# Pieces of the shared weights, an early first shared pair, a later fold and a reordered expert loop

### What is the reference?

```python
x = x + _L0_xattn_ref(_layernorm(x), ctx, ctx)      # 16 heads of 16, softmax over 128 rows of the same block
x = x + _L0_ffn_ref(_layernorm(x), ...)
x = x + _L1_xattn_ref(_layernorm(x), ctx, ...)
x = x + _L1_ffn_ref(_layernorm(x), ...)             # W_exp, butterfly, gelu, butterfly, W_con

def _L0_ffn_ref(x, Wr, rb, W1, W2, W3, Ws1, Ws2, Ws3):      # E = 8 experts, K = 2, hidden 512
    logits = jnp.einsum('bsd,de->bse', x, Wr) * SCALE
    _, idx = jax.lax.top_k(logits + rb, K)
    w = jax.nn.softmax(jnp.take_along_axis(logits, idx, axis=-1), axis=-1)
    w_full = jnp.sum(jax.nn.one_hot(idx, E) * w[..., None], axis=-2)
    h = jnp.einsum('bsd,edh->bseh', x, W1) * jax.nn.silu(jnp.einsum('bsd,edh->bseh', x, W3))
    out = jnp.einsum('bsed,bse->bsd', jnp.einsum('bseh,ehd->bsed', h, W2), w_full)
    hs = jnp.einsum('bsd,dh->bsh', x, Ws1) * jax.nn.silu(jnp.einsum('bsd,dh->bsh', x, Ws3))
    return out + jnp.einsum('bsh,hd->bsd', hs, Ws2)
```

### Which lines change?

The shared experts' three weight matrices are loaded and split in twelve pieces over twelve tiles of the attention; the up products of the first pair of blocks run in the last steps of the attention, in its score banks, and the routing chain is spread over more pairs. The turned rows `hr` have four buffers. In the routed experts the gate product stands ahead of the previous tile's transposes (and the silu ahead of the copy), the matrices of the second layer are loaded in pieces between GpSimd's butterfly steps, the fold and the late maximum stand at later tiles, and the gated rows of the DMA-turned tiles lie in PSUM.

```diff
-        hr = per("hr", [P, 2, 2, C, P], F16)
+        hr = per("hr", [P, 4, 2, C, P], F16)
...
+        def shared_up(pe, rows, h):
+
+            for kind, bank in ((0, G[h]), (1, U[h])):
+                for i in range(2):
+                    b = (2 * h + i) * P
+                    for j, (wp, xp) in enumerate(PARTS):
+                        for c in range(C):
+                            last = nc.tensor.matmul(bank[:, i, :], wsm[:, kind, wp, c * HS + b:c * HS + b + P],
+                                                    rows[:, :, xp, c, :], start=j == 0 and c == 0,
+                                                    stop=j == 2 and c == C - 1)
+            return last
...
-                        if 0 <= t - (NB - 6) < 3:
-                            i = t - (NB - 6)
-                            act.wait_ge(s_ws, 48)
-                            A.mul(wsm[:, i, HI, :], stage[:, i, :], WS).then_inc(s_wsh, 1)
+                        if 0 <= t - 16 < PIECES:
+                            i, cols = (t - 16) // 4, slice(t % 4 * D, (t % 4 + 1) * D)
+                            act.wait_ge(s_ws, 16 * PIECES)
+                            A.mul(wsm[:, i, HI, cols], stage[:, i, cols], WS).then_inc(s_wsh, 1)
+                        if t == NB - 1:
+                            A.activation(spare[:, 2, 1:2], ident[0:1, 0:1], ACT.Silu)
...
                         scores_turned(t + 1, 1)
+                        if t == NB - 1:
+                            pe.wait_ge(s_hq, 32)
+                            pe.wait_ge(s_ws, 17 * PIECES)
+                            pe.wait_ge(s_mx, 2 * NB)
+                            shared_up(pe, hq, 0).then_inc(s_up, 1)
+                        if t == NB:
+                            pe.wait_ge(s_exp, 2 * NB)
+                            shared_up(pe, hq, 1).then_inc(s_up, 1)
                         router(t - 3)
...
+                    mul(0, 0)
+                    mul(0, 1)
+                    rest(0, 0)
+                    rest(0, 1)
                     choose_first()
-                    for t in range(NP + 1):
+                    for t in range(1, NP + 1):
                         mul(t, 0)
                         rest(t, 0)
-                        if t == 0:
-                            choose_second()
                         mul(t, 1)
                         rest(t, 1)
-                        if t == 0:
-                            gates()
                         if t == 1:
+                            choose_second()
+                        if t == 2:
                             count()
                         add(t - 1, 0)
                         add(t - 1, 1)
-                        if t == 1:
+                        if t == 2:
                             place()
-                        if t == 2:
+                        if t == 3:
+                            gates()
+                        if t == 6:
                             shares()
                             experts()
...
-            FOLD_UP, FOLD_DN, LATE = 34, 46, 60
+            FOLD_UP, FOLD_DN, LATE = 41, 54, 66
...
-                        inner_rows(t - 1)
                         if t < NE:
                             pe.wait_ge(*rows_in(t))
                             if t >= 2:
                                 pe.wait_ge(s_sl4, t - 1)
                             product(Ge[t % 2][:, :], rows_at(t), 0, e, C, H).then_inc(s_g, 1)
+                        inner_rows(t - 1)
...
+                            if by_dma(t):
+                                dve.wait_ge(s_hl4, BASE_L + t)
+                            STT(he_at(t), Ue[t % 2][:, :], ES / (XS * WS), sg4[:, t % 2, :],
                                 ALU.mult, ALU.mult).then_inc(s_he, 1)
...
-                    pool.dma_start(wut[:, :, 0:D], WexpT.rearrange("(c p) d -> p c d", p=P)).then_inc(s_bl, 16)
...
+                    def matrices(n):
+
+                        if n % 2 == 1 and n // 2 < 6:
+                            to, a = BIGS[n // 4]
+                            r = a.shape[0] // P // 2
+                            o = n // 2 % 2 * r
+                            pool.dma_start(to[:, o:o + r, :], a[o * P:(o + r) * P, :].rearrange("(c p) d -> p c d", p=P)
+                                           ).then_inc(s_bl, 16)
...
-                    pool.wait_ge(s_bl, 16 * 11)
...
                     for n, (w, s, j) in enumerate(plan):
                         st = 2 ** s
+                        if n == len(plan) - 1:
+                            pool.wait_ge(s_bl, 16 * 14)
...
                         if n + 2 < len(plan):
                             load(n + 2)
+                        matrices(n)
```

More of the change, by code:

```diff
@@ L11 @@
 AX = mybir.AxisListType
-MASK_AT, GATE_AT, SLOTS_AT, ROUTED_AT = 16, 22, 42, 48
+MASK_AT, SLOTS_AT, GATE_AT, ROUTED_AT = 16, 36, 42, 48
 P = 128
@@ L141, in build_program @@
         s_hq = sem("s_hq")
+        s_up = sem("s_up")
+        PIECES = 12
+        HP2 = NH // C // 2
+        S = shared.enter_context(nc.psum_tensor("S", [P, 2, HP2, P], F32))
+        ST = shared.enter_context(nc.psum_tensor("ST", [P, 2, HP2, P], F32))
+        G, U = [[b[:, k, :, :].rearrange("p (i a) n -> p i (a n)", i=2) for b in (S, ST)] for k in range(2)]
+        def shared_up(pe, rows, h):
[8 more added lines that the diff above has]
+            return last
         s_first = sems("s_first", 2)
@@ L173, in build_program @@
             identb = sb("identb", [P, P], BF16)
-            self_ = sb("self", [P, HP2, P])
+            self_ = stage[:, 3, 0:HP2 * P].rearrange("p (j n) -> p j n", j=HP2)
             selb = sb("selb", [P, HP2, P], BF16)
-            S = ps_("S", [P, 2, HP2, P])
-            ST = ps_("ST", [P, 2, HP2, P])
             O = ps_("O", [P, HP2, P])
@@ L219, in turn, with shared_weights @@
                                                    ).then_inc(s_kT[t % 2], 16)
[L221 to L225, removed]
+                    def shared_weights(k):
+                        if 0 <= k < PIECES:
+                            w, q = (Ws3, Ws1, Ws2)[k // 4], k % 4
+                            c, o = divmod(q * D, w.shape[1])
+                            sp.dma_start(stage[:, k // 4, q * D:(q + 1) * D], w[c * P:(c + 1) * P, o:o + D]
+                                         ).then_inc(s_ws, 16)
                     def fill(t):
@@ L239, in turn_rows @@
                             sp.wait_ge(s_h1l, t + 1)
[L240 to L244, removed]
+                            if t >= 4:
+                                sp.wait_ge(s_h1Tst[t % 4], 16 * (t // 4))
+                                sp.wait_ge(s_lg, t - 3)
+                            sp.dma_start_transpose(hr[:, t % 4, :, :, :].rearrange("p l c n -> p (l c) n"), h1_at(t)
+                                                   ).then_inc(s_h1t[t % 4], 16)
                     def store_h1T(t):
                         if 0 <= t < NB - 1:
-                            sp.wait_ge(s_h1t[t % 2], 16 * (t // 2 + 1))
-                            sp.dma_start(h1T_d[t, :, :], hr[:, t % 2, :, :, :]).then_inc(s_h1Tst[t % 2], 16)
+                            sp.wait_ge(s_h1t[t % 4], 16 * (t // 4 + 1))
+                            sp.dma_start(h1T_d[t, :, :], hr[:, t % 4, :, :, :]).then_inc(s_h1Tst[t % 4], 16)
                     for t in range(0, 6, 2):
@@ L272, in _ @@
                                          h1T_d[0:2, :, :].rearrange("t p n -> p t n")).then_inc(s_hq, 16)
+                        if t == 19:
+                            for j in range(2):
+                                sp.wait_ge(s_x1st[j], 16)
                             sp.dma_start(xq[:, :, :], x1_d[0:2, :, :].rearrange("t p n -> p t n")).then_inc(s_hq, 16)
@@ L442, in selector, with shared_weights @@
                         V.tensor_copy(selb[:, :, :], self_[:, :, :]).then_inc(s_kf, 1)
[L444 to L448, removed]
+                    def shared_weights(k):
+                        if 0 <= k < PIECES:
+                            i, cols = k // 4, slice(k % 4 * D, (k % 4 + 1) * D)
+                            dve.wait_ge(s_wsh, k + 1)
+                            V.scalar_tensor_tensor(wsm[:, i, LO, cols], stage[:, i, cols], WS, wsm[:, i, HI, cols],
+                                                   ALU.mult, ALU.subtract).then_inc(s_ws, 1)
                     input_stats(0)
@@ L622, in router @@
                                 for c in range(C):
-                                    last = MM(Ml, hr[:, t % 2, xp, c, :], wrp[:, wp, c, :], start=i == 0 and c == 0,
+                                    last = MM(Ml, hr[:, t % 4, xp, c, :], wrp[:, wp, c, :], start=i == 0 and c == 0,
                                               stop=i == 2 and c == C - 1)
@@ L670, in build_program @@
             ao = sb("ao", [P, 2, 2, D])
-            U = [ph.enter_context(nc.psum_tensor(f"U{i}", [P, 2, 2 * P], F32)) for i in range(2)]
```

(76 more changed lines are left out.)

37 lines of the change are left out of this document (14 added, 23 removed).

### Where does the old version spend its time?

How to read it: one execution, slowest core, us unless ns; L and a number is a source line. 1 busy time by engine, 2 the same in 40 slices (tenths; PEclk the granted TensorE clock), 3 DMA queues, 4 the chain that set the end, 5 groups by cost and what they waited for, 6 DMA issues and landing times. The chain is left out here.

```text
span 1037.1 us, 25471 instructions
## 1 busy us (share of the span) xinstructions
PE 936.4 (90%) x8820; PEld 723.3 (70%) x8820; DVE 670.9 (65%) x1547; ACT 515.7 (50%) x1005; POOL 568.4 (55%) x715
## 2 busy tenths in 40 slices
PE   4878888758999879999799999959999999999998
PEld 3656666547888646666465655538989988899897
DVE  5978999857777424444344555468999965666554
ACT  3867889723555312222213233235445447767674
POOL 6867888403776349999999970156556301100000
PEclk9988999989999999999989999969999999999999
DMA  5677998676999495875437565634544302111110
GB/s 122 142 209 193 199 180 181 136 253 227 353 333 320 104 198 162 230 184 169 127 77 128 122 127 122 130 93 124 156 139 141 99 31 82 42 51 52 41 52 32
DMA packets 218674, 152.01 MB, mean 147 GB/s; under 512 B 138848, under 2 KB 202688, under 8 KB 216768
## 3 DMA queue, kind: packets, MB, share of 16 engines
q1 hardware_dynamic: 209328, 115.80, 44.9%
q0 software_dynamic: 9232, 34.67, 10.6%
HBM read 70.72 MB, written 48.10 MB: 115 GB/s over the span
## 5 line engine op out<-in xcount | busy, mean ns | idle before, releaser
L1203 DVE SCALAR_TENSOR_TENSOR he<-Ue,sg 128x512 f32<-128x512 f32 x71 | 49.1, 691 | 105.2 <-PE Ue L1102 51.7
L1102 PE MATMUL Ge<-wm,xT 128*128 x414 | 102.4, 384 | 5.5 <-DMA xT<-xs_d 4.5
L1102 PE MATMUL Ye<-wm,hT 128*128 x852 | 106.3, 275 | 0.4 <-DMA hT<-hs 0.2
L1102 PE MATMUL Ue<-wm,xT 128*128 x414 | 101.6, 382 | 0.0
L1102 PEld LDWEIGHTS Ye<-wm,hT 128*128 128x128 f16 x852 | 83.7, 99 | 25.5 <-issue 1.8
L1953 ACT ACTIVATE gf<-H,bup,wdesc 128x256 f32<-128x256 f32 x128 | 71.9, 564 | 53.4 <-DVE g L1926 33.1
L1982 PE MATMUL H<-T6s,wm 128*128 128x256 f16 x768 | 94.0, 273 | 2.9 <-PEq L1390 1.6
L1994 PE MATMUL Y<-wm,g 128*128 128x256 f16 x768 | 93.8, 273 | 0.8 <-DVE g L1926 0.7
L1168 ACT ACTIVATE sg<-Ge 128x512 f32<-128x512 f32 x71 | 42.4, 597 | 103.1 <-PE Ge L1102 103.1
L1423 POOL DMA_INDIRECT yg<-ys_d,slot x64 | 66.4, 1037 | 46.0 <-DMA ys_d<-ye 28.7
L405 DVE TENSOR_REDUCE nmx<-S 128x8 bf16<-128x1024 f32 x64 | 78.0, 1219 | 19.9 <-PE S L562 19.3
(11 more groups left out here) (290 smaller groups left out, 2338.8 us busy)
## 6 DMA issues: line engine op xcount, KB each, us to landing
stage<-in_L_ffn_W_dram SPq DMA_DIRECT2D x24, 512.0 KB, 7.2
xs_d<-zeros SPq DMA_DIRECT2D x36, 256.0 KB, 3.7
ys_d<-ye SPq DMA_DIRECT2D x71, 128.0 KB, 2.0
bw<-in_L_ffn_up_weights_dram POOLq DMA_DIRECT2D x7, 1024.0 KB, 6.4
bw<-_L_ffn_down_weights_dram POOLq DMA_DIRECT2D x7, 1024.0 KB, 5.7
xb<-in_x_dram SPq DMA_DIRECT2D x16, 256.0 KB, 3.6
cb<-in_ctx_dram SPq DMA_DIRECT2D x16, 256.0 KB, 3.6
x_d<-x SPq DMA_DIRECT2D x32, 128.0 KB, 3.4
```

What stands on the lines that cost most here:

```text
L1102: last = nc.tensor.matmul(bank, left[:, xp, c, :], wm[:, kind, bass.ds(e, 1), wp, c * width:(c + 1) * width], start=i == 0 and c == 0, sto ...
L1203: STT(he[:, t % 2, :], Ue[t % 2][:, :], ES / (XS * WS), sg4[:, t % 2, :], ALU.mult, ALU.mult).then_inc(s_he, 1)
```

### How long did it take before?

| | before |
|---|---|
| median of 3 runs | 1039.39 us (1037.69 to 1040.61) |
| profiled execution, own time | 1038.94 us |
| its span | 1037.1 us |
| PE busy | 936.4 us (90%) |
| DVE, ACT, POOL busy | 670.9, 515.7, 568.4 us |
| first shared up product | 215.59 us into the span |
| first routed expert product | 355.23 us into the span |
| wait for the last `ys_d` store, first gather | 682.14 us into the span |

### Faster or slower?

Faster: a run takes 2.5% less time than it did.

The changed kernel takes 1013.42 us (median, 1013.06 to 1014.61) against 1038.7 us for the kernel before: a ratio of 0.9754, 95% interval 0.9732 to 0.9776. The profiled execution took 1013.06 us, its span is 1011.1 us.

The account below looks back on a forecast made before the run. The prediction took the tensor engine to bound the kernel wherever the change acts, so only its gaps could be won. Gains at the seam and in the routed experts, less conversion costs, summed to about 25 us: 1015 us, range 1006 to 1026.

Parts of the forecast that it names:

- The fold's wait: Routed experts: the fold's 6.62 us wait for bdiag goes, with about 3 us of slow clock behind it: 9.5 us.
- The loads at the stage's start: Routed experts: the 4.48 us wait for xT goes, and the next two products' 2.27 and 2.39 us become 1.46: 6 us.
- The earlier start of GpSimd: Routed experts: GpSimd starts without waiting for the matrices' loads, some 20 us earlier, helping remove the wait for bdiag.
- The gate product first: Routed experts: putting the gate product ahead of the turned rows takes away two waits of 0.85 us: 1.7 us.
- The late maximum: Before the gather: ending later costs nothing while GpSimd's 28.7 us wait covers six tiles of 3.9 us; overrun contributes to about 1044 us.
- The second pair's start: Seam between first attention and shared experts: the second pair needs only its rows, starts near 218.5 instead of 223.96 us: 5.5 us.
- The waits on `hf`: Shared experts: waits of 1.94 us and about 5 us come from the top-2 chain; spreading it gives back some 4 us.
- The small conversions: First layer: twelve small conversions cost ACT and DVE more fixed time than three large ones: a loss of 1 to 2 us.

Follow-up runs that it names:

- the idle products: The changed kernel with 16 idle products (128x256) on TensorE in the gap before the second pair: 1010.66 us, ratio 0.9718 (0.9689 to 0.9747).

### Why was the prediction right: 1015 us forecast, 1013.4 us measured?

**The main cause.** Three quarters of the gain are the routed experts: with their changes alone on the kernel before, the time fell from 1039.9 to 1021.1 us, and the stage from 325.7 to 305.6 us. It was bound by TensorE with a few long gaps, and the change closed those gaps. The forecast gave the stage 17.2 us; in the changed kernel it gave 19.8. By the rows its waits and the slow products behind them come to 18.5 us (10.6, 6.2 and 1.7, below); the last 1.3 us are not traced.

**The fold's wait: right.** TensorE waited 6.62 us for GpSimd's butterfly matrix before folding it and then ran slowly; 9.5 us were forecast. The rows come to 10.6 us: the wait, and 4.0 us by which the fold and the two products behind it (3.57, 2.72 and 2.44 us) are longer than at the full clock (1.84, 1.47 and 1.46). Moving only the fold and the maximum to later tiles shortened the stage by 9.4 us, in a profile whose wait for `xT` happened to be 2.6 us longer, and the time to 1028.6 us.

**The loads at the stage's start: right.** The wait of 4.48 us for the turned rows `xT` and the slow products behind it were put at 6 us; by the rows they are 6.2. With the loads in pieces alone that wait went, the fold's fell from 6.6 to 3.4 us, and the stage was 11.2 us shorter. It overlaps with the later fold: 9.4, 11.2 and, for the gate product's place, 2.9 us add to more than 19.8, because two changes remove the same 3 us. The forecast counted the fold's wait once, for both together. The earlier start of GpSimd, put at some 20 us, was 21.6 us, but only 9.5 us of it were left when the butterfly matrix was ready; the later tile was needed to close the gap.

**The gate product first: too small to tell from the time.** 1.7 us were forecast. Alone it left the time as it was (ratio 1.0004); the two waits of 0.85 us are gone from the trace. The gated rows in PSUM did nothing: without them the kernel took 1013.3 us.

**The late maximum: right.** It moved by six tiles; GpSimd's wait for the last store before the gather fell from 28.7 to 6.1 us. At this 3.8 us for each tile, two more tiles would have used it up; that is an estimate, and no such kernel was run.

**The second pair's start: right in the sum, in part by luck.** With the first pair's products moved into the attention's last steps, 5.5 us were forecast; the second pair began 6.74 us earlier. But 3.0 of these came because the shared block itself began earlier, where the forecast had put a cost. From the block's start the pair came 4.69 us later instead of 8.41, which is 3.7 us: the term was 1.8 us too large. That part repeats: 8.40 to 8.41 us in five profiles of the old first layer, 4.68 to 4.80 in eight of the new one that load the pair's rows in the block. No run takes the early products back alone, so their worth in time is not shown by itself.

**The waits on `hf`: the step that failed.** Spreading the routing chain, which stood on DVE between TensorE's products, was to give back some 4 us of waits for the gated rows `hf`. From the second pair to the routed experts the time fell by only 0.3 us (131.3 to 131.0), and to 129.5 us in the shortest of five profiles with the spread chain. First, the waits on `hf` behind the pair's start fell by 1.6 us only, from 4.1 to 2.5; the waits for DVE's sums fell by 1.3 us beside them. Second, the slow clock behind a gap was put at nothing: before, the first pair's products paid for it; now the second pair's do, 8.0 us for both halves (217.22 to 225.24) where the next pair takes 5.2, and these 2.8 us took back what the waits had given. (In six other profiles with the pair's rows loaded in the block it took 6.5 to 7.8 us, so this price is 1.3 to 2.8 us.) Third, spreading the chain was no gain against leaving it in one piece behind the first pair: so placed, the stretch took 128.7 and 128.8 us in two profiles and the waits on `hf` were 1.8 and 1.1 us shorter. The kernel then took 1011.3 us, which is lower, but the intervals overlap.

**The small conversions: wrong sign for the first layer as a whole.** Splitting the shared weights in twelve small pieces was put at 1 to 2 us of cost; the attention came out 3.0 us shorter. The cost is real and larger than forecast: a middle tile takes 5.55 us on DVE, which has no gap, and 5.89 us with a piece, some 3.4 us over ten tiles. Up to the last score maximum it is met by shorter delays in the first half: tile 17 began 3.0 us earlier on average (118.7 us in five profiles of the old first layer, 115.7 in four of the new), and the last maximum at 199.5 and 199.3 us. What is left is the drain behind it, 14.3 to 14.4 us in five profiles of the new one against 16.4 to 16.8 in five of the old, where two of the three conversions of 1.22 us had stood. With DVE's pieces put late again it took 17.9 us, which fits; but four buffers for the turned rows instead of two came with the change, and no run takes them back alone. So the drain's 2 us are shown, their cause is argued, and the start of the shared block, 213.6 to 218.7 us in the five profiles and 212.5 to 215.1 in the four, is uncertain by as much. That the loads in pieces gave something is not shown: with three large loads again the time was the same, 1013.7 us.

So the total held because the terms that were read from single waits of a bound engine (6.6, 4.5 us) came true with their slow clock, and because the other errors cancelled by luck: against a sum of about 25 us the routed experts gave 2.6 us more and the attention some 4.5 us more, the second pair 1.8 us less, the waits behind it 3.7 us less and the rest of the kernel 0.8 us less, together 26.0.

### What carries over to other kernels?

Where one engine is busy nearly all of a stage, its few long waits can be summed, each with the slow matmuls right behind it; here that gave the stage within 3 us. Moving work out of a gap does not remove the slow clock that follows the gap: it goes to whatever product comes next. Work that is taken from a drain and spread over a stage whose engine has no gap is paid there, in every tile, and the other way round. A difference of a microsecond between two profiles needs a third before it is put down to the edit: the second pair, left alone, took 6.9 to 8.4 us by its rows from profile to profile, which is more than the idle products before it seemed to give.

### What was not expected of the hardware?

An attention with the same instructions took 213.6 to 218.7 us in five profiles; the difference lies in single tiles of 6 to 10 us among tiles of 5.55 us, most of them at places that change. The longest, tile 7, stands right behind a lump of 1.5 MB of loads: its keys, turned by DMA, landed 7.1 us after their issue, where the median is 3.6 us, and it came 4.2 us late. With the same lump in the changed kernel tile 7 was late again and the tiles after it were disturbed less; for the other long tiles the cause was not traced.
